# Two of five low one-hots stay on VectorE, three go to ScalarE as |distance| and Relu, and the gathers are shared out 126, 25, 174

## The chip, the cores and the metric

The kernel runs on one core of one Trainium2 chip. The metric is device time in microseconds (us); three runs of the kernel before gave a median of 4713.17 us.

## The reference

Two graph layers over 12500 nodes (128 features) and 400000 edges sorted by destination. The parts that matter here:

```python
h = jnp.maximum(_layernorm(x, axis=-1), 0.0)
x = x + _L0_gnn_ref(h, edge_index, edge_attr_16, ...)   # edge network, summed by destination
h = jnp.maximum(_layernorm(x, axis=-1), 0.0)
x = x + _L1_gnn_ref(h, edge_attr_64, ...)

# inside _L1_gnn_ref
z_node = feats_node @ Wn.T
z_src = z_node[src]
logits = z_src @ a_src + z_node[dst] @ a_dst + z_edge @ a_e
e = leaky_relu(logits, 0.2)
ex = exp(e - segment_max(e, dst)[dst])
alpha = ex / segment_sum(ex, dst)[dst]
h = segment_sum(alpha[:, None] * z_src, dst)
```

`z_src @ a_src` is one number for each source node (q below), so the kernel looks up q[src] for each edge, and needs the whole rows z_node[src] only for the last sum.

## The kernel before

Edges are handled in 625 groups of 640 (5 tiles of 128). The program is a row of blocks with a barrier of all engines between two of them. The blocks from the look-up on:

- **Look-up.** 125 strips of LOOK = 5 groups. For each group SyncE (SP) loads the low digits of the source numbers, the same row into all 128 partitions (`low_b[u]`, 160 KB, five slots). VectorE (DVE) makes the low one-hot by comparing it with the partition number (`low_one_hot`, L1128), TensorE multiplies it with the table q, which is held in three bf16 parts (15 matmuls of 128x98 for a group, L1096, "a batch"), and VectorE picks the right one of 98 columns with five instructions (`pick`, L1136). VectorE makes the one-hot of group g+2 right behind the pick of group g. A slot of `low_b` is loaded anew once its one-hot stands (L1057, L1059).
- **Rows.** The first 180 groups get their last sum in another way (the dense block). For the other 445 GpSimd (POOL) fetches the rows z[src] from memory with five indirect DMAs a group into one of GROWS = 4 buffers (`gather_group`, L1014), and another queue stores the group in a table `stage` in the order of the edges. This work is spread beside the blocks: EARLY groups in the look-up (stored from ScalarE's queue, L1080), MIDDLE in the softmax block (stored from SP, L1186), LATE in the dense block (stored from SP, L1412), and what is left in the tail (gathered and stored by POOL itself, L1684). A gather into a buffer waits until the store of four groups earlier has landed.
- **Softmax block**: logits, maxima, sums, alpha. **Dense block**: 16 rounds for the first 180 groups. **Tail**: the last sum from `stage`, group by group (L1746 matmuls), while POOL still gathers; behind its last gather POOL adds nine pieces of the dense block's result to the node table, one after the other (L1673 to L1678). A last block adds and stores the output.

Order is written out by hand; waits are on semaphores.

Of the kernel before, what the change touches and what calls it, by code (L numbers as in the profile page):

```python
# [25 lines left out]
TRING = 2 * THALF  # L26
STRIPS = 125
LOOK = 5
SOON = 3
GROWS = 4  # L30
DENSE_STRIPS = 36
EARLY = 148
MIDDLE = 25
LATE = 168
HOTS = 32
QUAD = 4

# [1 line left out]
def bass_gnn(nc, x, src, dst, src_el, dst_el, ea16, ea64, w_emb, b_emb, w_lin, b_lin, wn, we, wa, out, x_part=125):  # L39
# [71 lines left out]
    with whole:  # L111
# [905 lines left out]
        with ExitStack() as scores:  # L1017
# [5 lines left out]
            with ExitStack() as c:  # L1023
# [3 lines left out]
                gath = tensor(c, "gath", [P, GROWS, TILES, D])  # L1027
                low_b = tensor(c, "low_b", [P, LOOK, GROUP], BF16)
                low_hot = tensor(c, "low_hot", [P, LOOK, GROUP], BF16)
                high_row = tensor(c, "high_row", [P, HI])  # L1030
                picked = tensor(c, "picked", [P, LOOK, TILES, HI], BF16)
                q_nat = tensor(c, "q_nat", [HI, P])
# [5 lines left out]
                q_in, q_turned, q_chain, parts_set, look_const = (  # L1038
                    sem(c, n) for n in ("q_in", "q_turned", "q_chain", "parts_set", "look_const"))
                low_in = [sem(c, f"low_in{u}") for u in range(LOOK)]  # L1040
                low_hot_set, looked_up, look_set, src_in, flags_in = (
                    sem(c, n) for n in ("low_hot_set", "looked_up", "look_set", "src_in", "flags_in"))
                q_dst_in = sem(c, "q_dst_in")
                block = c.enter_context(nc.Block())
                low_v = lo_tab.rearrange("(g j) p -> g (j p)", j=TILES)

                @block.sync
                def _(sp):
                    sp.dma_start(q_nat[:, :], q_tab.rearrange("(h l) a -> h (l a)", h=HI)).then_inc(q_in, 16)
                    for u in range(LOOK):  # L1050
                        sp.dma_start(low_b[:, u, :], low_v[u:u + 1].to_broadcast([P, GROUP])).then_inc(low_in[u], 16)
                    sp.dma_start(src_i[:, :], src_el).then_inc(src_in, 16)
                    for k in range(6):
                        sp.dma_start(flags[:, k, :], flag_tab[k]).then_inc(flags_in, 16)
                    with sp.Fori(0, STRIPS - 1) as i:
                        for u in range(LOOK):
                            sp.wait_ge(low_hot_set, i * LOOK + (u + 1))  # L1057
                            alone(sp)
                            sp.dma_start(low_b[:, u, :], low_v[bass.ds(i * LOOK + (u + LOOK), 1)].to_broadcast([P, GROUP])  # L1059
                                         ).then_inc(low_in[u], 16)  # L1060
                    sp.wait_ge(flags_in, 96)
                    sp.wait_ge(jumps_set, 16 * x_blocks)
                    sp.dma_start(q_dst[:, :], jump[0:n_edges].rearrange("(q e) a -> q (e a)", q=STRIPS)).then_inc(q_dst_in, 16)
                    sp.wait_ge(q_dst_in, 16)
# [10 lines left out]

                @block.scalar
                def _(act):
                    for n in range(EARLY):
                        act.wait_ge(gath_in[n % GROWS], 80 * (n // GROWS + 1))
                        act.dma_start(stage[n], gath[:, n % GROWS, :, :].rearrange("p j d -> p (j d)")).then_inc(staged[n % GROWS], 16)  # L1080
                    for u in range(GROWS):
                        act.wait_ge(staged[u], 16 * ((EARLY - 1 - u) // GROWS + 1))

                @block.tensor
                def _(pe):
# [3 lines left out]
                    pe.sem_inc(look_set, LOOK)  # L1089
                    with pe.Fori(0, STRIPS) as i:  # L1090
                        for u in range(LOOK):
                            pe.wait_ge(low_hot_set, i * LOOK + (u + 1))
                            pe.wait_ge(look_set, i * LOOK + (u + 1))
                            for j in range(TILES):
                                for k in range(3):
                                    ins = pe.matmul(ps_q[u][:, j * HI:(j + 1) * HI], low_hot[:, u, j * P:(j + 1) * P],  # L1096
                                                    q_part[:, k, :], start=(k == 0), stop=(k == 2))
                            ins.then_inc(looked_up, 1)

                @block.vector  # L1100
                def _(v):
                    chain = [0]

                    def then(ins):
# [2 lines left out]
                        ins.then_inc(q_chain, 1)  # L1107
                        v.wait_ge(q_chain, chain[0])

                    v.wait_ge(src_in, 16)  # L1110
                    then(v.tensor_scalar(high_i[:, :], src_i[:, :], 7, None, ALU.arith_shift_right))
                    then(v.tensor_copy(high_e[:, :], high_i[:, :]))
# [7 lines left out]
                    then(v.tensor_copy(q_back[:, 1, :], q_part[:, 1, :]))  # L1120
                    then(v.tensor_tensor(q_rest[:, 1, :], q_rest[:, 0, :], q_back[:, 1, :], ALU.subtract))
                    v.tensor_copy(q_part[:, 2, :], q_rest[:, 1, :]).then_inc(parts_set, 1)
                    v.wait_ge(look_const, 1)

                    def low_one_hot(u, loaded):

                        v.wait_ge(low_in[u], loaded)
                        v.tensor_scalar(low_hot[:, u, :], low_b[:, u, :], row_col[:, 0:1], None, ALU.is_equal).then_inc(low_hot_set, 1)  # L1128

                    def pick(g, u):  # L1130

# [6 lines left out]
                                                         accum_out=q_src[:, bass.ds(t, 1)])  # L1138
                        ins.then_inc(look_set, 1)

                    for u in range(2):
                        low_one_hot(u, 16)
                    with v.Fori(0, STRIPS - 1) as i:
                        for u in range(LOOK):
                            pick(i * LOOK + u, u)
                            low_one_hot((u + 2) % LOOK, i * 16 + 16 * (1 + (u + 2) // LOOK))
                    for u in range(LOOK):
                        pick((STRIPS - 1) * LOOK + u, u)
                        if u + 2 < LOOK:
                            low_one_hot(u + 2, STRIPS * 16)  # L1150


# [751 lines left out]
```

## Time and profile before

| | us |
|---|---|
| median of three runs | 4713.17 (4698.64 to 4713.92) |
| profiled execution | 4710.01, its span 4708.4 |
| look-up, first pick to last pick | 1394.6 to 2390.0 |
| softmax block | 2398 to 2611 |
| dense block | 2612 to 3787 |
| tail, to POOL's last gather | 3787 to 4578 |

The span is what the profiler saw of the profiled execution. Times in rows are counted from its start. PE is TensorE's matmul, PEld its weight load, DVE VectorE, ACT ScalarE, POOL GpSimd, SP SyncE; a q behind a name is the engine's own instruction queue. PEclk or "granted clock" is TensorE's clock as a share of 2.4 GHz.

### The profile page before, as it was taken

The page shows a single profiled execution, that of the slowest core. Times are in us where ns is not written, and L with a number is a line of the kernel's source. Part 1 is how long each engine was busy: PE and PEld are TensorE (multiplying, and loading weights), DVE is VectorE, ACT ScalarE, POOL GpSimd, SP SyncE. Part 2 cuts the span into 40 slices and gives each one's busy share as a digit, 9 for nine tenths or more (in the row PEclk, how much of TensorE's full clock was granted, in tenths as well). Part 3 has the DMA queues.
Part 4 walks back from the last instruction along what each step waited for, and adds up shares of the span by engine and source line. Part 5 has one row for each costly group of instructions (what it writes and reads, how often), then busy time and mean ns, then how long its engine had stood idle before and what let it go on. Part 6 is the DMA issues. An engine that isn't in the chain of part 4 may idle for free. (4 is left out here: it accounts for less than half of the span.)

```text
span 4708.4 us, 122772 instructions
## 1 busy us (share of the span) xinstructions
PE 3463.0 (74%) x30053; PEld 2898.7 (62%) x30053; DVE 3569.0 (76%) x15234; ACT 805.3 (17%) x1961; POOL 3171.9 (67%) x3260
## 2 busy tenths in 40 slices
PE   0188888888426777777730599999999978888862
PEld 0166666666425666666620488899889967767652
DVE  4588888888428999999982588888888856666642
ACT  0033333333300000000000122222222211111110
POOL 0177777775177777777767677777777368777772
PEclk9999999998657777776655699889898899999975
DMA  2344444443236777777723544444444168888875
GB/s 106 107 139 138 138 139 138 138 139 110 72 91 184 209 210 209 210 208 210 209 86 110 154 107 107 107 107 104 109 105 107 58 213 277 280 280 282 279 222 144
DMA packets 514147, 746.53 MB, mean 159 GB/s; under 512 B 101045, under 2 KB 363306, under 8 KB 512848
## 3 DMA queue, kind: packets, MB, share of 16 engines
q1 hardware_dynamic: 278476, 396.39, 26.3%
q0 software_dynamic: 86048, 182.32, 17.4%
q10 hardware_dynamic: 149494, 166.69, 11.5%
q14 instruction: 120, 0.98, 0.1%
q8 instruction: 9, 0.15, 0.0%
HBM read 567.52 MB, written 177.38 MB: 158 GB/s over the span
## 5 line engine op out<-in xcount | busy, mean ns | idle before, releaser
L1014 POOL DMA_INDIRECT gath<-z_table,src_g x2225 | 2254.4, 1013 | 709.1 <-issue 667.2
L1096 PE MATMUL ps_q<-q_part,low_hot 128*128 128x98 bf16 x9375 | 724.4, 249 | 288.2 <-DVE low_hot L1128 275.5
L1096 PEld LDWEIGHTS ps_q<-q_part,low_hot 128*128 128x128 bf16 x9375 | 609.0, 121 | 403.7 <-DVE low_hot L1128 403.7
L1136 DVE SCALAR_TENSOR_TENSOR picked<-high_row,high_e,ps_q 128x98 bf16<-128x98 f32 x3125 | 787.9, 311 | 24.4 <-PE ps_q L1096 1.3
L1507 PE MATMUL ps_a<-high_hot,low_hot 128*128 128x98 f32 x4096 | 721.1, 331 | 31.9 <-DVE high_hot L1550 16.6
L612 POOL TENSOR_TENSOR product<-edge_f,v_edge 128x320 f32<-128x320 f32 x630 | 601.1, 973 | 207.5 <-DVE r_e L725 207.1
L1507 PEld LDWEIGHTS ps_a<-high_hot,low_hot 128*128 128x128 f32 x4096 | 634.1, 228 | 118.8 <-issue 45.4
L1550 DVE TENSOR_SCALAR high_hot<-count_row,digit_c,alpha_c 128x98 f32<-128x98 f32 x2048 | 696.4, 340 | 0.7 <-issue 0.6
L1746 PE MATMUL ps_w<-rows,hot 128*64 128x128 f32 x4500 | 586.0, 281 | 129.5 <-DVE hot L1771 67.8
L1549 DVE TENSOR_SCALAR low_hot<-count_row,digit_c 128x128 f32<-128x128 f32 x2048 | 578.7, 283 | 120.0 <-PE ps_a L1507 58.6
L687 PEld LDWEIGHTS ps_s<-hot,hid 128*65 128x65 f32 x6300 | 447.7, 139 | 347.7 <-ACT hid L625 273.7
L1746 PEld LDWEIGHTS ps_w<-rows,hot 128*64 128x64 f32 x4500 | 493.0, 139 | 178.9 <-DVE hot L1771 110.7
L712 DVE SCALAR_TENSOR_TENSOR hot<-dst_e,neg_base,cols 128x320 f32<-128x320 f32 x633 | 502.2, 794 | 121.4 <-issue 110.1
L687 PE MATMUL ps_s<-hot,hid 128*65 128x64 f32 x6300 | 487.7, 225 | 130.2 <-ACT hid L625 116.3
L678 PE MATMUL ps_u<-w_emb_x,ea 128*128 128x320 f32 x1262 | 482.2, 464 | 63.5 <-DMA ea<-in_ea 63.5
L1764 DVE SCALAR_TENSOR_TENSOR hot<-dst_e,neg_base,cols 128x320 f32<-128x320 f32 x453 | 250.4, 553 | 246.9 <-issue 246.7
L1514 PE MATMUL ps_h<-z_all,piece_a 128*128 128x128 f32 x3136 | 353.9, 276 | 0.0
L1514 PEld LDWEIGHTS ps_h<-z_all,piece_a 128*128 128x128 f32 x3136 | 352.9, 193 | 0.0
L625 ACT ACTIVATE hid<-ps_u 128x320 f32<-128x320 f32 x631 | 276.7, 438 | 443.6 <-PE ps_s L687 267.0
L1461 ACT ACTIVATE piece_a<-ps_a 128x392 f32<-128x392 f32 x512 | 252.0, 497 | 496.2 <-PE ps_a L1507 484.4
L725 DVE TENSOR_REDUCE r_e<-product 128x320 f32 (+1 forms) x630 | 297.7, 472 | 1.4 <-issue 0.2
L1128 DVE TENSOR_SCALAR low_hot<-low_b,row_col 128x640 bf16<-128x640 bf16 x625 | 242.8, 389 | 26.0 <-DMA low_b<-lo_tab 26.0
(309 smaller groups left out, 2452.1 us busy)
## 6 DMA issues: line engine op xcount, KB each, us to landing
rows<-stage SPq DMA_DIRECT2D x456, 320.0 KB, 3.9
edge_f<-in_ea ACTq DMA_DIRECT2D x636, 160.0 KB, 2.3
low_b<-lo_tab SPq DMA_DIRECT2D x625, 160.0 KB
stage<-gath SPq DMA_DIRECT2D x193, 320.0 KB
stage<-gath ACTq DMA_DIRECT2D x148, 320.0 KB
gath<-z_table,src_g POOLq DMA_INDIRECT x2225
stage<-gath POOLq DMA_DIRECT2D x104, 320.0 KB, 4.6
ea<-in_ea SPq DMA_DIRECT2D x636, 40.0 KB, 2.1
```

Of the source, the lines that this page charges most:

```text
L612: pool.tensor_tensor(product[:, u % HALF, :, :], edge_f[:, u, :, :], v_all, ALU.mult).then_inc(product_set, 1)
L678: pe.matmul(ps_u[u % 2][:, 0:TILES * H], ea[:, u, :], w_emb_x[:, :], start=True, stop=True).then_inc(embedded, 1)
L687: ins = pe.matmul(ps_s[u][0:H + 1, 0:W], hid[:, u % 2, j, :], hot[:, u, j, :], start=(j == 0), stop=(j == TILES - 1))
L712: v.scalar_tensor_tensor(out=hot[:, u], in0=dst_e[:, bass.ds(g * TILES, TILES)].unsqueeze(2).to_broadcast([P, TILES, W]), scalar=neg_base[ ...
L1014: pool.indirect_dma_start(rows[:, j, :], None, z_table, bass.IndirectOffsetOnAxis(ap=src_g[:, t:t + 1], axis=0)).then_inc(rows_in, 16)
L1096: ins = pe.matmul(ps_q[u][:, j * HI:(j + 1) * HI], low_hot[:, u, j * P:(j + 1) * P], q_part[:, k, :], start=(k == 0), stop=(k == 2))
L1136: ins = v.scalar_tensor_tensor(out=picked[:, u, j, :], in0=high_row[:, :], scalar=high_e[:, bass.ds(t, 1)], in1=ps_q[u][:, j * HI:(j + 1) ...
L1507: pe.matmul(ps_a[k // QUAD % 4][:, at:at + HI], low_hot[:, k % HOTS, :], high_hot[:, k % HOTS, :], start=True, stop=True).then_inc(piece_d ...
L1514: ins = pe.matmul(ps_h[:, 0:D], piece_a[:, h, :], z_all[:, h, :], start=(h == 0), stop=(h == HI - 1))
L1549: v.tensor_scalar(low_hot[:, k % HOTS, :], count_row[:, :], digit_c[:, 0, k:k + 1], None, ALU.is_equal)
L1550: v.tensor_scalar(high_hot[:, k % HOTS, :], count_row[:, 0:HI], digit_c[:, 1, k:k + 1], alpha_c[:, k:k + 1], ALU.is_equal, ALU.mult).then_ ...
L1746: ins = pe.matmul(ps_s[u % THALF][:, 0:D], hot[:, u, j, :], rows[:, u, j, :], start=(j == 0), stop=(j == TILES - 1))
```

## The change

In the look-up VectorE keeps the one-hots of slots 0 and 2. ScalarE makes those of slots 1, 3 and 4 in two passes: |low_b - partition| into one scratch tile, then Relu(1 - that), which is one where the distance is zero. Each pass waits for the one before. The stores of gathered rows stay on ScalarE's queue and now stand between its one-hots: store n comes behind the first strip i with n < 1.053 i - 9.7, the rest behind the last strip. Of the 445 groups of rows the look-up takes 126 (148 before), the softmax block 25 as before, the dense block 174 (168), and so the tail 120 (104).

```diff
-EARLY = 148
+EARLY = 126
 MIDDLE = 25
-LATE = 168
+LATE = 174
...
+                def wait_low_hot(eng, i, u):
+                    if u in BY_ACT:
+                        eng.wait_ge(low_a_set, i * len(BY_ACT) + (BY_ACT.index(u) + 1))
+                    else:
+                        eng.wait_ge(low_v_set, i * len(BY_DVE) + (BY_DVE.index(u) + 1))
...
                 @block.scalar
                 def _(act):
-                    for n in range(EARLY):
-                        act.wait_ge(gath_in[n % GROWS], 80 * (n // GROWS + 1))
-                        act.dma_start(stage[n], ...).then_inc(staged[n % GROWS], 16)
+                    act.wait_ge(look_const, 2)
+                    n = 0
+                    for i in range(STRIPS):
+                        for k, u in enumerate(BY_ACT):
+                            m = i * len(BY_ACT) + k
+                            act.wait_ge(low_in[u], i * 16 + 16)
+                            if m:
+                                act.wait_ge(low_a_set, m)
+                            act.activation(apart[:, :], low_b[:, u, :], ACT.Abs, bias=neg_row[:, 0:1]).then_inc(apart_set, 1)
+                            act.wait_ge(apart_set, m + 1)
+                            if i:
+                                act.wait_ge(looked_up, (i - 1) * LOOK + u + 1)
+                            act.activation(low_hot[:, u, :], apart[:, :], ACT.Relu, bias=1.0, scale=-1.0).then_inc(low_a_set, 1)
+                        while n < EARLY and (i == STRIPS - 1 or n < GATHERS_PER_LOOK * i - GATHERS_BEHIND):
+                            act.wait_ge(gath_in[n % GROWS], 80 * (n // GROWS + 1))
+                            act.dma_start(stage[n], ...).then_inc(staged[n % GROWS], 16)
+                            n += 1
...
                         for u in range(LOOK):
                             pick(i * LOOK + u, u)
-                            low_one_hot((u + 2) % LOOK, i * 16 + 16 * (1 + (u + 2) // LOOK))
+                            if (u + 2) % LOOK in BY_DVE:
+                                low_one_hot((u + 2) % LOOK, i * 16 + 16 * (1 + (u + 2) // LOOK))
```

BY_ACT is (1, 3, 4), BY_DVE (0, 2). SP's reloads and TensorE's batches wait through `wait_low_hot`.

VectorE's queue in a strip of the look-up before, from the end of the pick of slot 1 to the start of that of slot 2 (picked is the pick's output, ps_q1 and ps_q2 the sums it reads, low_hot the one-hot; ISA and REGISTER_ALU are address work):

```order
L1136 ISA
L1136 SCALAR_TENSOR_TENSOR picked,q_src<-high_row,high_e,ps_q1 128x98
L1128 TENSOR_SCALAR low_hot<-low_b,row_col 128x640 [waits low_in3]
L1132 REGISTER_ALU
L1136 ISA [waits look_set,looked_up]
L1136 SCALAR_TENSOR_TENSOR picked,q_src<-high_row,high_e,ps_q2 128x98
```

And the same place now:

```order
L1164 ISA
L1164 SCALAR_TENSOR_TENSOR picked,q_src<-high_row,high_e,ps_q1 128x98
L1160 REGISTER_ALU
L1164 ISA [waits look_set,looked_up]
L1164 SCALAR_TENSOR_TENSOR picked,q_src<-high_row,high_e,ps_q2 128x98
```

The one-hot between the picks of slots 1 and 2 is gone; so are those behind the picks of slots 2 and 4. Those behind the picks of slots 0 (for slot 2) and 3 (for slot 0 of the next strip) stay.

ScalarE's queue in the look-up before: behind the barrier stores and nothing else.

```order
L1076 UNCONDITIONAL_BRANCH [waits barrier_Pool_Activation_PE_DVE_SP_release]
L1080 DMA stage<-gath 128x640 [waits gath_in0]
L1080 DMA stage<-gath 128x640 [waits gath_in1]
L1080 DMA stage<-gath 128x640 [waits gath_in2]
L1080 DMA stage<-gath 128x640 [waits gath_in3]
```

Now, from the end of strip 10, behind which the first store stands, through strip 11:

```order
L1099 ACTIVATE apart<-low_b,neg_row 128x640 [waits low_a_set,low_in4]
L1103 ACTIVATE low_hot<-apart 128x640 [waits looked_up,apart_set]
L1106 DMA stage<-gath 128x640 [waits gath_in0]
L1099 ACTIVATE apart<-low_b,neg_row 128x640 [waits low_a_set,low_in1]
L1103 ACTIVATE low_hot<-apart 128x640 [waits looked_up,apart_set]
L1099 ACTIVATE apart<-low_b,neg_row 128x640 [waits low_a_set,low_in3]
L1103 ACTIVATE low_hot<-apart 128x640 [waits looked_up,apart_set]
L1099 ACTIVATE apart<-low_b,neg_row 128x640 [waits low_a_set,low_in4]
L1103 ACTIVATE low_hot<-apart 128x640 [waits looked_up,apart_set]
L1106 DMA stage<-gath 128x640 [waits gath_in1]
```

Eleven strips (0 to 10) of six activations stand ahead of the first store; from there on about one store stands behind each strip.

## Rows read from the trace of the kernel before

**Rows 1.** The page: span, and TensorE's clock in 40 slices

```profile
span 4708.4 us, 122772 instructions
PEclk9999999998657777776655699889898899999975
```

**Rows 2.** Busy time by stage; columns are named in its first row

```profile
core 0: us, PE busy (x) PEld busy (x) DVE busy (x) ACT busy (x) POOL busy (x), PEclk, DMA share, GB/s
1440.00:2389.00 949.00, 707.61 (x9180) 594.59 (x9180) 926.39 (x6734) 0.00 (x0) 708.93 (x740) 0.71 0.77 208
2398.00:2612.00 214.00, 16.90 (x74) 13.92 (x74) 98.52 (x55) 6.09 (x6) 171.66 (x127) 0.52 0.26 84
2612.00:3787.00 1175.00, 1109.95 (x7466) 1019.27 (x7466) 962.67 (x4394) 274.40 (x595) 827.98 (x841) 0.86 0.40 105
3787.00:4582.00 795.00, 660.34 (x4861) 539.80 (x4861) 524.82 (x1330) 119.87 (x442) 632.13 (x647) 0.97 0.85 269
```

**Rows 3.** Waits at block ends: waiter, releaser, us in total, times, longest

```profile
DVE base_next L1553 <- PEq L1153: 102.8, 1, 102.8
POOL gath L1014 <- POOLq L1023: 24.0, 1, 24.0
POOL cols L1668 <- POOLq L1351: 83.9, 1, 83.9
```

**Rows 4.** Timeline of POOL: start, us, instruction, idle before it

```profile
1439.61 1.01 POOL L1014 DMA_INDIRECT gath<-z_table,src_g  x1 [0.30 <-issue]
...
1444.69 0.94 POOL L1014 DMA_INDIRECT gath<-z_table,src_g  x1 [0.30 <-issue]
...
2373.38 0.95 POOL L1014 DMA_INDIRECT gath<-z_table,src_g  x1 [0.30 <-issue]
2398.32 3.62 POOL L1014 DMA_INDIRECT gath<-z_table,src_g  x1 [23.99 <-POOLq L1023]
...
4543.74 0.58 POOL L1684 DMA_DIRECT2D stage<-gath  x1
...
4571.38 0.59 POOL L1684 DMA_DIRECT2D stage<-gath  x1
```

**Rows 5.** The tile stage: its stores, and landing of POOL's own

```profile
L1412 SPq DMA_DIRECT2D stage<-gath x168: 327/332/14304, 2624.1 to 3704.9; - x168
L1080 ACTq DMA_DIRECT2D stage<-gath x148: 338/338/376, 1448.1 to 2377.3; - x148
L1186 SPq DMA_DIRECT2D stage<-gath x25: 332/332/368, 2418.1 to 2609.2; - x25
DMA to landing us min/median/max: 2.5/4.3/5.6
```

**Rows 6.** Timeline of VectorE at the end of the look-up's first stall, and at TensorE's fast level

```profile
1426.72 0.39 DVE L1128 TENSOR_SCALAR low_hot<-low_b,row_col 128x640 bf16<-128x640 bf16 x1 [26.00 <-DMA low_b<-lo_tab]
1427.02 0.31 DVE L1136 SCALAR_TENSOR_TENSOR picked<-high_row,high_e,ps_q 128x98 bf16<-128x98 f32 x1
...
1911.28 0.31 DVE L1136 SCALAR_TENSOR_TENSOR picked<-high_row,high_e,ps_q 128x98 bf16<-128x98 f32 x1
...
1912.47 0.38 DVE L1128 TENSOR_SCALAR low_hot<-low_b,row_col 128x640 bf16<-128x640 bf16 x1
1912.77 0.31 DVE L1136 SCALAR_TENSOR_TENSOR picked<-high_row,high_e,ps_q 128x98 bf16<-128x98 f32 x1
```

**Rows 7.** Timeline of the look-up at TensorE's slow level, and a fast batch

```profile
1900.13 0.38 DVE L1128 TENSOR_SCALAR low_hot<-low_b,row_col 128x640 bf16<-128x640 bf16 x1
1900.57 1.19 PEld L1096 LDWEIGHTS ps_q<-q_part,low_hot 128*128 128x128 bf16 x15 [0.52 <-DVE low_hot L1128]
1902.14 0.32 DVE L1136 SCALAR_TENSOR_TENSOR picked<-high_row,high_e,ps_q 128x98 bf16<-128x98 f32 x1
...
1909.93 0.70 PEld L1096 LDWEIGHTS ps_q<-q_part,low_hot 128*128 128x128 bf16 x15 [0.79 <-DVE low_hot L1128]
```

**Rows 8.** Activations in other blocks: ns min/median/max, first and last start, shapes

```profile
L625 ACT ACTIVATE hid<-ps_u x631: 418/439/442, 211.6 to 1151.7; 128x320 f32<-128x320 f32 x158
L1461 ACT ACTIVATE piece_a<-ps_a x512: 491/497/517, 2646.4 to 3754.8; 128x392 f32<-128x392 f32 x171
```

**Rows 9.** The tail: POOL's stores in 200 us, and busy times around 4540 us

```profile
L1684 POOL DMA_DIRECT2D stage<-gath x28: 578/586/598, 4294.5 to 4492.8; - x28
4520.00:4540.00 20.00, 17.59 (x132) 14.44 (x132) 13.91 (x36) 3.12 (x13) 15.72 (x18) 1.00 0.71 231
4540.00:4560.00 20.00, 8.20 (x34) 6.53 (x33) 5.50 (x14) 1.01 (x4) 15.73 (x18) 0.56 0.48 145
```

More of the change, by code:

```diff
@@ L28 @@
 LOOK = 5
+BY_ACT = (1, 3, 4)
+BY_DVE = (0, 2)
+GATHERS_PER_LOOK = 1.053
+GATHERS_BEHIND = 9.7
 SOON = 3
@@ L1029, in bass_gnn @@
                 low_hot = tensor(c, "low_hot", [P, LOOK, GROUP], BF16)
+                apart = tensor(c, "apart", [P, GROUP], BF16)
+                neg_row = tensor(c, "neg_row", [P, 1])
                 high_row = tensor(c, "high_row", [P, HI])
@@ L1040, in bass_gnn @@
                 low_in = [sem(c, f"low_in{u}") for u in range(LOOK)]
-                low_hot_set, looked_up, look_set, src_in, flags_in = (
-                    sem(c, n) for n in ("low_hot_set", "looked_up", "look_set", "src_in", "flags_in"))
+                low_v_set, low_a_set, apart_set, looked_up, look_set, src_in, flags_in = (
+                    sem(c, n) for n in ("low_v_set", "low_a_set", "apart_set", "looked_up", "look_set", "src_in", "flags_in"))
                 q_dst_in = sem(c, "q_dst_in")
@@ L1056, in _ @@
                         for u in range(LOOK):
-                            sp.wait_ge(low_hot_set, i * LOOK + (u + 1))
+                            wait_low_hot(sp, i, u)
                             alone(sp)
@@ L1077, in _ @@
                 def _(act):
-                    for n in range(EARLY):
-                        act.wait_ge(gath_in[n % GROWS], 80 * (n // GROWS + 1))
-                        act.dma_start(stage[n], gath[:, n % GROWS, :, :].rearrange("p j d -> p (j d)")).then_inc(staged[n % GROWS], 16)
+                    act.wait_ge(look_const, 2)
[13 more added lines that the diff above has]
+                            act.wait_ge(gath_in[n % GROWS], 80 * (n // GROWS + 1))
+                            act.dma_start(stage[n], gath[:, n % GROWS, :, :].rearrange("p j d -> p (j d)")).then_inc(staged[n % GROWS], 16)
+                            n += 1
                     for u in range(GROWS):
@@ L1091, in _ @@
                         for u in range(LOOK):
-                            pe.wait_ge(low_hot_set, i * LOOK + (u + 1))
+                            wait_low_hot(pe, i, u)
                             pe.wait_ge(look_set, i * LOOK + (u + 1))
@@ L1108, in then @@
                         v.wait_ge(q_chain, chain[0])
+                    v.tensor_scalar(neg_row[:, :], row_col[:, :], -1.0, None, ALU.mult).then_inc(look_const, 1)
                     v.wait_ge(src_in, 16)
@@ L1122, in _ @@
                     v.tensor_copy(q_part[:, 2, :], q_rest[:, 1, :]).then_inc(parts_set, 1)
-                    v.wait_ge(look_const, 1)
+                    v.wait_ge(look_const, 2)
                     def low_one_hot(u, loaded):
                         v.wait_ge(low_in[u], loaded)
-                        v.tensor_scalar(low_hot[:, u, :], low_b[:, u, :], row_col[:, 0:1], None, ALU.is_equal).then_inc(low_hot_set, 1)
+                        v.tensor_scalar(low_hot[:, u, :], low_b[:, u, :], row_col[:, 0:1], None, ALU.is_equal).then_inc(low_v_set, 1)
                     def pick(g, u):
@@ L1139, in pick @@
                         ins.then_inc(look_set, 1)
-                    for u in range(2):
+                    for u in BY_DVE[:1]:
                         low_one_hot(u, 16)
@@ L1145, in _ @@
                             pick(i * LOOK + u, u)
-                            low_one_hot((u + 2) % LOOK, i * 16 + 16 * (1 + (u + 2) // LOOK))
+                            if (u + 2) % LOOK in BY_DVE:
+                                low_one_hot((u + 2) % LOOK, i * 16 + 16 * (1 + (u + 2) // LOOK))
                     for u in range(LOOK):
                         pick((STRIPS - 1) * LOOK + u, u)
-                        if u + 2 < LOOK:
+                        if u + 2 in BY_DVE:
                             low_one_hot(u + 2, STRIPS * 16)
```

## Prediction

> **What bounds the kernel now.** I read the page first: TensorE's clock [rows 1] stands near 0.7 in the slices of the look-up and near 1 in the tail. Then the busy times by stage [rows 2]. In the look-up VectorE is busy 926 of 949 us, so VectorE sets its pace. In the softmax block no engine computes for more than half of the time, and VectorE waits 102.8 us at the block's end [rows 3]: its arithmetic is done long before the block is, and what comes last is SP's store of POOL's 25th gather, at 2609.2 [rows 5]. In the dense block TensorE is busy 1110 of 1175 us and POOL stands idle for the last 83.9 us [rows 3]. In the tail POOL issues from the start to 4578 without a pause worth the name (632 busy of 795 us, the rest is the 0.30 us between two DMAs), and behind its last gather come the nine pieces and the barrier.
>
> So there are two chains in turn. VectorE sets the look-up; POOL's 445 gathers set the softmax block and the tail. A gather group that leaves the look-up is free only where POOL now idles.
>
> **The look-up strip, with TensorE at its fast level (2.4 GHz).** From pick to pick 1912.77 - 1911.28 = 1.49 us a group, of it 1912.77 - 1912.47 = 0.30 for the one-hot and 1.19 for the pick [rows 6]: 7.45 us a strip. After: 5 x 1.19 + 2 x 0.30 = 6.55 us. TensorE, 0.70 us a batch [rows 7], fits.
>
> **At the slow level (1.2 GHz)** the sum is another. From the start of a one-hot to the pick that uses it pass 1902.14 - 1900.13 = 2.01 us (0.44 to TensorE's start, 1.57 for the batch) [rows 7]. Before, VectorE has 0.30 + 1.19 + 0.30 = 1.79 us of work in between, so it waits 0.22 us in every second group, some 8.0 us a strip. After, between VectorE's own one-hot for slot 2 and its pick stand only 0.30 + 1.19 = 1.49 us, as the one-hot that lay there went to ScalarE: 0.52 us of wait, and again for slot 0. With some 0.06 us where TensorE has just finished slot 3, a strip takes 6.55 + 1.04 + 0.06 = 7.65 us. Not 1.45 us are saved there but 0.35.
>
> The granted clock of 0.71 [rows 2] is a mix of the two levels, about 0.42 of the time fast. The strip before is by that mix 7.75 us; 124 of them end at 2389, as the trace shows. After, the strip depends on the mix: all fast 6.55, the same mix as now 1 / (0.58/7.65 + 0.42/6.55) = 7.15. No row shows which. For more fast time: TensorE gets its batches closer together (slots 0 and 1, then 2, 3 and 4, without a wait between), and where it waits little, in the dense block and the tail, the clock is 0.86 and 0.97 [rows 2]. I take 0.15 of the time slow: 1 / (0.15/7.65 + 0.85/6.55) = 6.69 us, nearer to the all-fast bound. The Trainium skill (TensorE: Matmul & The Clock Gate, Part 1) says that the throttled clock is the default and activity releases it; by that rule the denser batches raise the clock, and if they held it all the time the strip would be 6.55.
>
> **ScalarE.** From 439 ns for 320 elements and 497 for 392 [rows 8] follow 0.81 ns an element, so 0.70 us for 640. Six passes, each with some 0.1 us for the semaphore (my estimate; the 0.44 us from a one-hot of 0.38 to its batch shows 0.06), are 4.8 us, with a store's 0.34 [rows 5] 5.2 us a strip: below 6.55, so ScalarE hides. Queued behind its waits are its own next one-hots; each is made nearly a strip ahead of its batch (it needs only the same slot's last batch done), so 3 or 4 us late cost nothing. The Trainium skill (ScalarE: Activation LUTs, Rules for kernel authors) speaks against the change: relu and the like belong on VectorE, up to about three times faster in bf16. The trace's 0.38 us of VectorE against my two passes of 0.70 us agrees, but ScalarE computes nothing in this stage [rows 2]. By the same page an activation of 640 with a bias column takes about 0.81 us, an estimate that makes 5.9 us of the six passes and the store, still under 6.55.
>
> **When the look-up block ends.** Not VectorE ends it but the stores and POOL. Strip 1's first pick starts at 1427.02 + 1.19 + 0.30 = 1428.5 [rows 6] (the stall on the loads before it stays), strip i at 1428.5 + 6.69 (i - 1). Store 0 stands behind ScalarE's strip 10; I put it 2.5 us into that strip, after the reload of low_b and two passes each for slots 3 and 4. So 1488.7 + 2.5 = 1491, landed 4.3 us later [rows 5]: 1495.5. Gather 4 needs it and would else have started at 1439.6 + 4 x 6.32 = 1465: POOL newly loses some 30 us. (6.32 us is the pace now: 2374.3 - 1439.6 over 148 [rows 4].) From there a store comes every 6.69/1.053 = 6.35 us, about POOL's own pace. Store 120 stands behind strip 124: 1428.5 + 123 x 6.69 + 2.5 + 4.3 = 2258. It frees the buffer for gather 124; two gathers 12.6, landing 2.5 (1445.6 to 1448.1 [rows 4, 5]), last store and barrier some 6: the softmax block starts at 2280 where it started at 2398.3 [rows 4]. That is -118 us. One tenth of a us in the strip is 12.3 us here.
>
> SP's last load (q_dst) stood 16 us ahead of the barrier; it is issued once strip 123's one-hots stand, at about 1428.5 + 122 x 6.69 + 3 = 2248, landed 2264, so it hides.
>
> **Softmax block**: same 25 gathers, same POOL pace: 0. **Dense block**: six gathers more, 6 x 6.43 = 39 us (3704.9 - 2624.1 over 168 [rows 5]), hide in POOL's 83.9 us of idle: 0; with that cover gone they would cost up to 39.
>
> **Tail**: 16 groups more on the engine that sets its end. The last groups take (4571.38 - 4543.74)/4 = 6.91 us each [rows 4]; where the tail's loads compete it is (4492.8 - 4294.5)/27 = 7.34 [rows 9]. TensorE falls from 17.6 to 8.2 us busy in 20 at 4540 [rows 9]: there the sums have caught up with POOL and wait for it, so the 16 come at the lower price: 16 x 6.91 = +111, less about 2 as the catching up comes some 30 us (4 groups) earlier: +109.
>
> **Sum**: -118 + 109 = -9 us. The profiled execution's 4710.0 (span 4708.4, 1.6 around it) is 3 us below the median of the runs; I set the forecast between, at 4703 us.
>
> **Bounds.** Strip of 6.55: POOL's pace rules from gather 4 on, 1494 + 1 + 122 x 6.32 + 8 = 2274, -124 + 109 = -15. If POOL also drops to its plain 0.95 + 0.30 us a DMA [rows 4], 6.25 a group, as fewer one-hots of VectorE lie beside it: another -8, -23. Strip of 7.65: 2398, 0 + 109 = +109. Break-even is a strip of 6.77.
>
> **Rivals.**
> 1. *TensorE's clock keeps its mix* (slower). The place is VectorE's wait for slots 2 and 0; the price 0.52 us each at the slow level. Strip 7.15, block end 2336, -62 + 109 = +47: 4757 us. It decides from a strip of 6.77 us, that is from about 0.24 of the time at the slow level. For it: the mix of 0.71 is the mean over 949 us in which VectorE never paused [rows 2], so a busy VectorE alone does not hold the level. Against it: batches come 14% closer.
> 2. *The reload loop.* A slot is free only after Relu, then SP, the load, Abs, Relu: with 1.6 us of passes a load may take 4.9 us. Nothing shows its landing; before, the loop had over 7 us and never waited. The DMA engines go from 0.77 [rows 2] to about 0.83. With 5.6 us the strip is 7.2: +50, 4760 us.
> 3. *Half mix*, strip 6.8 to 6.95: +4 to +22, 4714 to 4732.
> 4. *POOL relieved*, -23: 4688 us.
>
> **Chances.** Forecast (strip 6.55 to 6.75) 0.50; rival 1 0.15; rival 2 0.07; rival 3 0.20; rival 4 0.08. A measurement of this kernel tells about 0.3% (14 us) from no change. The forecast's cases run from -15 to -2, so I count 0.29 of it as faster and 0.21 as same; rival 3 gives 0.12 same and 0.08 slower. Faster 0.37, same 0.33, slower 0.30. The range reaches from rival 4 to rivals 1 and 2: 4686 to 4762; the forecast's own is 4694 to 4712.
>
> **What would show it.** In the profile after: picks from pick to pick 1.19 us where no one-hot stands between; at slow level a wait of VectorE for TensorE of about 0.5 us ahead of slots 0 and 2, none at the fast level; the look-up's granted clock above 0.85 (0.71 would make rival 1 right); ScalarE some 600 us busy in it; POOL idle some 30 us before its 21st indirect DMA, its block end near 2280; the softmax block unchanged at 213 us; POOL's idle at the dense block's end down from 84 to about 45 us; the tail 109 us longer. Wrong would be the forecast if ScalarE or a load sets the strip, or if the tail's end isn't POOL's.

## The result, and the profile after

| | before | after |
|---|---|---|
| median of six runs each, us | 4714.58 (4698.64 to 4717.2) | 4740.42 (4733.1 to 4747.31) |
| ratio, 95% interval | | 1.0061 (1.0044 to 1.0078) |
| profiled execution, us | 4710.01 | 4746.28 |

The changed kernel is 0.6% slower, where the prediction had 9 us less. The profiled executions stand 36 us apart and the medians 26: the profiled run of before took 5 us less than the median of its kernel, that of after 6 us more. The account below is made between the two profiles, so it has to come to 36.

The page of the changed kernel begins with the span and has TensorE's clock in 40 slices:

```profile
span 4744.6 us, 124035 instructions
PEclk9999999998668998998556888888888999999555
```

The look-up fills slices 12 to 18 here and 12 to 19 before. Its digits are 8 and 9, where they were 6 and 7 [rows 1]. The busy times by stage, of after:

```profile
core 0: us, PE busy (x) PEld busy (x) DVE busy (x) ACT busy (x) POOL busy (x), PEclk, DMA share, GB/s
1440.00:2280.00 840.00, 514.29 (x9150) 466.33 (x9148) 816.78 (x6351) 571.03 (x730) 588.34 (x620) 0.91 0.76 215
2302.00:2515.00 213.00, 17.19 (x74) 14.28 (x74) 99.08 (x55) 6.53 (x6) 169.97 (x125) 0.52 0.26 85
2516.00:3697.00 1181.00, 1119.43 (x7466) 1034.79 (x7466) 965.11 (x4394) 273.68 (x595) 855.08 (x871) 0.85 0.41 108
3697.00:4618.00 921.00, 690.99 (x4861) 565.45 (x4861) 527.07 (x1331) 119.41 (x442) 733.28 (x743) 0.87 0.78 244
```

VectorE is still busy nearly all of the look-up (817 of 840 us), ScalarE now 571, and the granted clock is 0.91, where it was 0.71 [rows 2]. The tail's clock fell from 0.97 to 0.87, and two windows of after show where:

```profile
4360.00:4380.00 20.00, 17.97 (x138) 14.81 (x137) 14.34 (x37) 3.51 (x13) 16.04 (x16) 1.00 0.91 279
4400.00:4420.00 20.00, 6.96 (x30) 5.94 (x31) 3.73 (x9) 0.54 (x2) 15.43 (x19) 0.50 0.46 136
```

At 4400 the sums have caught up with POOL. TensorE works 7 of 20 us, as it did only from 4540 on before [rows 9]. From there on the stage is POOL's alone for 200 us, where it was for 40.

POOL's timeline shows the block borders; its first instruction in a block stands behind the barrier:

```profile
1494.86 0.94 POOL L1018 DMA_INDIRECT gath<-z_table,src_g  x1 [30.14 <-DMA stage<-gath]
...
2286.41 0.94 POOL L1018 DMA_INDIRECT gath<-z_table,src_g  x1 [8.22 <-DMA stage<-gath]
...
2303.49 3.61 POOL L1018 DMA_INDIRECT gath<-z_table,src_g  x1 [4.90 <-POOLq L1027]
...
3696.69 0.42 POOL L1697 IOTA cols<- 128x320 f32 x1 [53.58 <-POOLq L1380]
...
3702.59 0.96 POOL L1018 DMA_INDIRECT gath<-z_table,src_g  x1 [0.15 <-issue]
...
4612.60 0.94 POOL L1018 DMA_INDIRECT gath<-z_table,src_g  x1 [0.30 <-issue]
```

The first row is the 21st indirect DMA of the look-up, gather 4, which waited 30.14 us for store 0. The block's end follows a wait of 8.22 us for a late store. At the dense block's end POOL is idle for 53.58 us (83.9 before [rows 3]). Between these borders the two profiles differ so:

| from border to border of POOL's chain | before | after | difference | forecast |
|---|---|---|---|---|
| end of the look-up block | 2398.3 | 2303.5 | -94.8 | -118 |
| softmax block | 214.1 | 212.8 | -1.3 | 0 |
| dense block, to the tail's first gather | 1180.7 | 1186.3 | +5.6 | 0 |
| tail, first to last gather | 785.1 | 911.0 | +125.9 | +109 |
| rest | 130.2 | 131.1 | +0.9 | 0 |
| sum | | | +36.3 | -9 |

So 45 us are missed: 23 in the look-up, 17 in the tail, 5 elsewhere (most of it in the dense block).

The waits of after between 1440 and 2290 (who waited for whom, us in total, times, longest):

```profile
ACT apart L1099 <- DMA low_b<-lo_tab: 239.6, 210, 4.2
...
POOL gath L1018 <- DMA stage<-gath: 83.2, 47, 30.1
...
PE ps_q L1123 <- ACT low_hot L1103: 25.0, 47, 1.3
DVE picked L1164 <- PE ps_q L1123: 21.7, 44, 0.9
```

Two things stand here. POOL waits 83 us for stores, 30 of them in the stall that was foreseen, the other 53 spread over 46 waits. And VectorE's waits for TensorE come to only 22 us in 850, by this view.

ScalarE's two passes (ns min/median/max, first and last start):

```profile
L1099 ACT ACTIVATE apart<-low_b,neg_row x375: 827/828/830, 1377.3 to 2275.1; 128x640 bf16<-128x640 bf16 x188
L1103 ACT ACTIVATE low_hot<-apart x375: 736/737/739, 1378.2 to 2276.0; 128x640 bf16<-128x640 bf16 x188
```

The span of VectorE's picks, and three places of its timeline:

```profile
L1164 DVE SCALAR_TENSOR_TENSOR picked<-high_row,high_e,ps_q x3125: 296/313/320, 1392.6 to 2278.7; 128x98 bf16<-128x98 f32 x196
```

```profile
1426.78 0.32 DVE L1164 SCALAR_TENSOR_TENSOR picked<-high_row,high_e,ps_q 128x98 bf16<-128x98 f32 x1 [0.51 <-PE ps_q L1123]
...
1899.75 0.31 DVE L1164 SCALAR_TENSOR_TENSOR picked<-high_row,high_e,ps_q 128x98 bf16<-128x98 f32 x1
1899.99 0.31 DVE L1164 SCALAR_TENSOR_TENSOR picked<-high_row,high_e,ps_q 128x98 bf16<-128x98 f32 x1
...
1902.42 0.32 DVE L1164 SCALAR_TENSOR_TENSOR picked<-high_row,high_e,ps_q 128x98 bf16<-128x98 f32 x1
1902.70 0.32 DVE L1164 SCALAR_TENSOR_TENSOR picked<-high_row,high_e,ps_q 128x98 bf16<-128x98 f32 x1
...
1902.94 0.31 DVE L1164 SCALAR_TENSOR_TENSOR picked<-high_row,high_e,ps_q 128x98 bf16<-128x98 f32 x1
```

The strip is (2279.0 - 1426.8)/124 = 6.87 us, not 6.69 (2279.0 is the end of the last pick). Within a group the five picks start 0.24 us apart (1902.94 - 1902.70). The group changes without a one-hot in between at three places of a strip: ahead of slots 2, 3 and 0. Ahead of slot 0 the step is 0.28 us here (1902.70 - 1902.42), ahead of slot 3 it is 0.24 (1899.99 - 1899.75), as within a group. The view's idle times do not count the 0.03 or 0.04 us between these, since the picks are 0.31 us long and overlap. A wait that short is found from start to start, not in the view of waits.

Taken over all strips from the sixth on, the means from start to start, in us, are these. Fast and slow are the granted clock at that pick, 1.00 or 0.50; the slow level had 23, 22 and 16 of about 120 strips.

| step of VectorE's picks | mean | clock fast | clock slow |
|---|---|---|---|
| ahead of slot 2 | 0.376 | 0.269 | 0.830 |
| ahead of slot 3 | 0.255 | 0.248 | 0.290 |
| ahead of slot 0 | 0.339 | 0.275 | 0.754 |

The strip's length, wherever the clock was 1.00 from its start to its end, is 6.67 us in the mean, where the prediction had 6.55.

### The profile page after: what moved, and what is told of

The parts are those of the page before. It is cut to its first block and busy times, and to the rows that moved or that the text cites. A ratio compares the mean times of both kernels' runs of the same rounds, so it can differ in the third digit from the quotient of the medians.

```text
span 4744.6 us, 124035 instructions
## 1 busy us (share of the span) xinstructions
PE 3298.6 (70%) x30053; PEld 2808.2 (59%) x30053; DVE 3464.2 (73%) x14860; ACT 1390.5 (29%) x2711; POOL 3183.9 (67%) x3276
## 5 line engine op out<-in xcount | busy, mean ns | idle before, releaser
L1164 DVE SCALAR_TENSOR_TENSOR picked<-high_row,high_e,ps_q 128x98 bf16<-128x98 f32 x3125 | 772.3, 312 | 25.4 <-PE ps_q L1123 24.9
L1123 PE MATMUL ps_q<-q_part,low_hot 128*128 128x98 bf16 x9375 | 530.9, 219 | 371.0 <-DVE low_hot L1156 339.8
L1775 PE MATMUL ps_w<-rows,hot 128*64 128x128 f32 x4500 | 612.1, 289 | 227.2 <-DMA rows<-stage 141.7
L1123 PEld LDWEIGHTS ps_q<-q_part,low_hot 128*128 128x128 bf16 x9375 | 481.8, 105 | 420.3 <-DVE picked L1164 345.8
L1536 PEld LDWEIGHTS ps_a<-high_hot,low_hot 128*128 128x128 f32 x4096 | 646.7, 233 | 108.0 <-issue 38.8
L1775 PEld LDWEIGHTS ps_w<-rows,hot 128*64 128x64 f32 x4500 | 514.8, 144 | 278.0 <-issue 182.1
L1099 ACT ACTIVATE apart<-low_b,neg_row 128x640 bf16<-128x640 bf16 x375 | 310.5, 828 | 351.4 <-DMA low_b<-lo_tab 335.4
L1754 ACT ACTIVATE window<-ps_w 64x128 f32<-64x128 f32 x450 | 121.6, 270 | 828.0 <-PE ps_w L1775 827.1
```

What stands on the lines that cost most here:

```text
L1164: ins = v.scalar_tensor_tensor(out=picked[:, u, j, :], in0=high_row[:, :], scalar=high_e[:, bass.ds(t, 1)], in1=ps_q[u][:, j * HI:(j + 1) ...
L1536: pe.matmul(ps_a[k // QUAD % 4][:, at:at + HI], low_hot[:, k % HOTS, :], high_hot[:, k % HOTS, :], start=True, stop=True).then_inc(piece_d ...
L1775: ins = pe.matmul(ps_s[u % THALF][:, 0:D], hot[:, u, j, :], rows[:, u, j, :], start=(j == 0), stop=(j == TILES - 1))
```

## The experiments

In the expectations theory P is the account by POOL's chain: POOL's gathers and their stores end the look-up block, the softmax block and the tail, so the time is read at POOL's borders. Ratios are against the kernel before, run beside it: 4715.01 us (e1 to e4), 4716.64 (e5 to e8) and 4714.13 (e9 and e10).

### The shares alone

The kernel before with the shares of the changed one:

```diff
-EARLY = 148
+EARLY = 126
-LATE = 168
+LATE = 174
```

> The kernel before with the new shares alone (126, 25, 174; its look-up unchanged). Theory P (POOL's gathers are the chain; a group moved to the tail costs its full price there): the look-up block still ends near 2398, POOL only idles there some 165 us instead of 24; the tail takes 16 groups more. At 6.91 us each that is +109 us (4824 us); at the 126 us by which the changed kernel's tail grew it is +126 us (4840 us). Theory V (the longer tail of the changed kernel is its own, not the shares'): well under +100 us. The trace also shows whether the first 90 groups of the tail are slower (7.82 us as in the changed kernel) or as before (7.62 us).

4828.49 us, ratio 1.0241 (1.0224 to 1.0258), +113 us. POOL's timeline:

```profile
2395.40 3.62 POOL L1014 DMA_INDIRECT gath<-z_table,src_g  x1 [159.85 <-POOLq L1023]
...
4687.37 0.94 POOL L1014 DMA_INDIRECT gath<-z_table,src_g  x1 [0.30 <-issue]
```

With 22 gathers fewer the border stays at 2395, since VectorE sets it, and POOL stands idle for 160 us. The tail, from 3792.65 to 4688.3, is 895.7 us, 110.6 longer than before. The term +109 for 16 more groups is confirmed, and the tail of the changed kernel (911.0) is 15 us longer than the same 120 groups here.

### The one-hots alone

The changed kernel with the shares of before, and stores placed earlier so that 148 fit:

```diff
-GATHERS_PER_LOOK = 1.053
-GATHERS_BEHIND = 9.7
+GATHERS_PER_LOOK = 1.09
+GATHERS_BEHIND = 5.0
-EARLY = 126
+EARLY = 148
-LATE = 174
+LATE = 168
```

> The changed kernel's look-up with the shares of before (148, 25, 168) and its stores in step with the gathers (store n behind the first strip with n < 1.09 i - 5, the rest behind the last). Theory P: 148 gathers at 6.27 us from 1440 end at 2368, so the block ends near 2380 although VectorE is done near 2279; the rest is as before: -16 to -20 us against before (4696 us). Theory V (VectorE's shorter look-up counts in full): -95 to -110 us (4610 us).

4706.96 us, ratio 0.9984 (0.9975 to 0.9994), -8 us; I had expected 4696. VectorE's picks and POOL's border:

```profile
L1164 DVE SCALAR_TENSOR_TENSOR picked<-high_row,high_e,ps_q x3125: 296/311/319, 1396.2 to 2277.4; 128x98 bf16<-128x98 f32 x196
```

```profile
2378.12 3.62 POOL L1018 DMA_INDIRECT gath<-z_table,src_g  x1 [4.85 <-POOLq L1027]
```

VectorE makes its last pick at 2277, 112 us earlier than before, and the block ends only 20 us earlier, because 148 gathers at POOL's pace last until then. The 20 us are POOL's idle of 24.0 us [rows 3], of which 4.85 are left. Four fifths of VectorE's gain bring nothing. Of the 20 us the tail takes back some: its stores run from 3795.0 to 4576.1, 781.1 us, against 766.5 before for the same 104 groups.

### The stores sooner

The changed kernel with the two constants of the stores alone; store 0 moves from behind strip 10 to behind strip 5:

```diff
-GATHERS_PER_LOOK = 1.053
-GATHERS_BEHIND = 9.7
+GATHERS_PER_LOOK = 1.09
+GATHERS_BEHIND = 5.0
```

> The changed kernel, store n behind the first strip with n < 1.09 i - 5 instead of 1.053 i - 9.7. Theory P: POOL's 83 us of waiting for stores in the look-up go, its 126 gathers end near 2235; now VectorE's last pick ends the block, near 2285 against 2303: -18 us against the changed kernel (4722 us), no more, because the strip stays at 6.87 us. Rival (late stores are the whole of the missing gain): -60 us or more. If ScalarE now waits for gathers, the strip gets longer and nothing is gained.

4725.03 us, ratio 1.0021 (1.0011 to 1.0031), so 15.4 us less than the changed kernel's 4740.42 by the medians. In its trace the block's border is

```profile
2282.05 3.62 POOL L1018 DMA_INDIRECT gath<-z_table,src_g  x1 [50.24 <-POOLq L1027]
```

The border came 21.4 us earlier (2303.49 to 2282.05). POOL's waiting now stands at the end of the block, not in front of stores, and it is VectorE's last pick that ends the block. That pick ended 5 us earlier as well (2274.0 against 2279.0, strips of 6.84 us against 6.87), so the late stores cost some 16 of the 21 us. I had expected 18 us less, and 15.4 came. POOL's idle at the dense block's end rose to 62.3 us.

### Reload released by the first pass

SP reloads a slot of `low_b` for ScalarE's slots once Abs has read it, not once Relu has written the one-hot:

```diff
-                            wait_low_hot(sp, i, u)
+                            if u in BY_ACT:
+                                sp.wait_ge(apart_set, i * len(BY_ACT) + (BY_ACT.index(u) + 1))
+                            else:
+                                wait_low_hot(sp, i, u)
```

> The changed kernel, SP reloads ScalarE's slots of low_b once the distance pass has read them, not after Relu. Theory R (the reload loop holds the strip at 6.87 us): ScalarE's 240 us of waits for low_b shrink and the strip falls towards 6.7 us, -20 us (4720 us). Theory D (VectorE's own work and its waits for TensorE at the slow level make the 6.87 us): the strip stays within 0.03 us and the time within 5 us of the changed kernel (4740 us).

4741.39 us, ratio 1.0059 (1.0043 to 1.0076): the changed kernel's time. The picks end at

```profile
L1167 DVE SCALAR_TENSOR_TENSOR picked<-high_row,high_e,ps_q x3125: 296/312/320, 1397.0 to 2280.4; 128x98 bf16<-128x98 f32 x196
```

The first stall ended 6 us later in this execution (1433.0), so the strip is (2280.7 - 1433.0)/124 = 6.84 us. That is what e2 and e3 show too (6.84 both), without this edit. Three loads of five may leave up to 0.74 us earlier, and ScalarE's waits for loads only fell from 240 to 232 us. So this run alone is a weak test of the reload loop (rival 2). The stronger one is the next run: there the same loop keeps up with a strip of 6.59 us, so it does not set 6.87.

### One of three parts of q

TensorE multiplies each one-hot with one of the three bf16 parts of q: 5 matmuls a group instead of 15.

```diff
-                                for k in range(3):
+                                for k in range(1):
...
-                                                    q_part[:, k, :], start=(k == 0), stop=(k == 2))
+                                                    q_part[:, k, :], start=True, stop=True)
```

> The changed kernel with one of the three bf16 parts of q in the look-up (5 matmuls a group instead of 15; two thirds of the look-up's products are left out). A batch is then short at either level of the clock, so VectorE never waits for TensorE. By my account of the strip (6.55 us of work, 0.10 us because a pick right behind a pick starts 30 ns later, 0.17 us of waits for slow batches, the rest longer one-hots) it falls from 6.87 to about 6.70 us; stores in step with strips bring the block's end 20 us earlier: 4720 us. If the strip stays at 6.85 the waits were not TensorE's; if it falls to 6.55 the 30 ns were waits too.

4708.7 us, ratio 0.9986 (0.9975 to 0.9997), where I had expected 4720. The kernel leaves out two thirds of the look-up's products. The strip is (2245.1 - 1427.7)/124 = 6.59 us. The cost of VectorE's picks, out of the view that groups instructions by line (busy, mean ns, idle before them), here and then in the changed kernel:

```profile
L1164 DVE SCALAR_TENSOR_TENSOR picked<-high_row,high_e,ps_q 128x98 bf16<-128x98 f32 x3035 | 737.3, 306 | 0.5 <-PE ps_q L1123 0.2
```

```profile
L1164 DVE SCALAR_TENSOR_TENSOR picked<-high_row,high_e,ps_q 128x98 bf16<-128x98 f32 x3021 | 746.5, 312 | 21.9 <-PE ps_q L1123 21.4
```

and the busy times of the look-up here:

```profile
1440.00:2240.00 800.00, 315.07 (x3035) 235.08 (x3035) 799.48 (x6313) 569.20 (x728) 582.17 (x614) 0.50 0.77 223
```

VectorE is busy 799.5 of 800 us, and the strip is 6.59 where the sum of its own instructions had given 6.55. I had expected 6.70, as I took 0.03 us between two groups for VectorE's own. It was waiting too. From start to start the steps ahead of slots 2, 3 and 0 are 0.238, 0.238 and 0.243 us here, against 0.376, 0.255 and 0.339 in the changed kernel. These three make 0.25 of the 0.28 us between 6.87 and 6.59, and they are VectorE's waits for batches: 0.14, 0.02 and 0.10 us a strip. With the clock fast they are 0.03, 0.01 and 0.03 us each time, 0.06 us of the mean strip; with it slow 0.59, 0.05 and 0.51, some 0.19 of the mean strip. What 6.59 has above the bare sum of 6.55 is no wait for a batch: about one one-hot in four lasts longer than the usual 0.38 us (up to 0.62) and holds up the next pick, 0.06 us a strip here and 0.07 in the changed kernel. (The parts of the 6.55 are rounded up a little.) ScalarE, with the same 728 passes and stores, hides behind 6.59 as well.

The clock is the surprise of this run. TensorE's matmuls are busy 315 of 800 us and the granted clock is 0.50, its level of 1.2 GHz. With three times the matmuls it was 0.91.

### More in the dense block

The kernel before with 13 more groups in the dense block, taken from the tail:

```diff
-LATE = 168
+LATE = 181
```

> The kernel before with LATE 181 instead of 168 and nothing else; the tail keeps 91 groups. Theory P (POOL's gathers are the chain and only its idle 84 us at the end of the dense block is free room): 13 groups x 6.45 us fill that idle, the dense block ends at most a few us later, and the tail is 13 x 6.9 to 7.3 us shorter, -90 us (4624 us), if the sums over 445 groups, some 750 us, are then done no later than POOL's pieces. Rival: the tail is bound by its sums or the dense block by POOL's extra work beside TensorE: -40 us or less.

4643.61 us, ratio 0.9837 (0.9817 to 0.9857), -73 us. POOL at the dense block's end:

```profile
3795.55 0.42 POOL L1668 IOTA cols<- 128x320 f32 x1 [10.66 <-POOLq L1351]
...
3801.44 0.96 POOL L1014 DMA_INDIRECT gath<-z_table,src_g  x1 [0.15 <-issue]
```

POOL's idle of 83.9 us shrank to 10.7, the block took 10 us longer (1190.5 us against 1180.7), and 13 groups left the tail. I had expected -90, 13 times 6.91. POOL's last store came 80 us earlier (4581.3 to 4501.2), but the profiled execution only 66 us (4710.01 to 4644.24). The remaining 14 us lie behind POOL's last store, in the nine pieces that POOL adds one after the other. The second and the ninth of them, before and here:

```profile
4602.03 1.66 POOL L1678 DMA_INDIRECT x_table<-piece_h,piece_i  x1 [3.37 <-DMA piece_i<-idx_tab]
...
4658.33 1.63 POOL L1678 DMA_INDIRECT x_table<-piece_h,piece_i  x1 [2.53 <-DMA piece_i<-idx_tab]
```

```profile
4523.13 1.75 POOL L1678 DMA_INDIRECT x_table<-piece_h,piece_i  x1 [3.76 <-DMA piece_i<-idx_tab]
...
4591.68 1.63 POOL L1678 DMA_INDIRECT x_table<-piece_h,piece_i  x1 [2.60 <-DMA piece_i<-idx_tab]
```

Seven pieces take (4658.33 - 4602.03)/7 = 8.04 us each before, and (4591.68 - 4523.13)/7 = 9.79 us here. Before, the sums had caught up with POOL and ended at 4604, so most pieces had the DMA engines nearly to themselves. Here the sums still load rows at full pace (at 4540 the DMA share is 0.74 and TensorE busy 17.8 of 20 us) and end at 4575, so the loads of the pieces wait longer. The other traces go the same way: in e9 below the sums run until 56 us behind POOL's last store and a piece takes 9.13 us; here it is 73 us and 9.79, and in the other ten it is 20 to 22 us and 7.98 to 8.19. That the traffic is the reason is read from these traces; no run took it away by itself.

### New shares and one-hots

The changed kernel with the sooner stores (1.09, 5.0), EARLY 132, LATE 182:

```diff
-EARLY = 126
+EARLY = 132
-LATE = 174
+LATE = 182
```

> The changed kernel's look-up with stores in step (n < 1.09 i - 5) and shares 132, 25, 182: POOL's idle used up in the look-up and in the dense block. Theory P: look-up block 117 us shorter, dense block the same, tail 106 groups (+14 us), plus the some 15 us by which the tail runs slower in every kernel with ScalarE's one-hots so far: -88 us (4627 us), no better than the new dense share alone without any change of the one-hots. Theory V (the look-up's gain adds to the share's): -180 us.

4642.43 us, ratio 0.9835 (0.9815 to 0.9855). I had expected 4627. It is no better than the kernel before with LATE 181, so with these shares the one-hots bring nothing. The border of the look-up is at 2289.51. POOL idles 17.0 us ahead of it and 9.3 us at the dense block's end, so both idle places are small. But its tail has 106 groups where the kernel with LATE 181 has 91, and 15 groups at 6.91 us are 104 us, which eats the 108 us that the border comes earlier.

### The best of both

The one-hots with EARLY 148 (POOL never idle in the look-up) and LATE 181:

```diff
-EARLY = 126
+EARLY = 148
-LATE = 174
+LATE = 181
```

(with 1.09 and 5.0 as above)

> The changed kernel's one-hots with shares 148, 25, 181 and stores in step (n < 1.09 i - 5). Theory P: POOL's chain as in the kernel before with LATE 181 (4644 us), less the 20 us by which the look-up block ended sooner in the run of the one-hots with the old shares, plus the 12 to 17 us of the slower tail: 4636 us, within 10 us of it. Theory V: the shorter look-up is now worth its 100 us, since the tail has fewer groups: 4540 us.

4626.32 us, ratio 0.981 (0.9793 to 0.9826), -88 us and the fastest kernel of this study; I had expected 4636. Its look-up, from the view of busy times:

```profile
1440.00:2280.00 840.00, 503.41 (x9169) 453.37 (x9166) 819.48 (x6372) 572.58 (x732) 634.87 (x668) 0.93 0.77 223
```

POOL is busy 635 us there, where it was 588 in the changed kernel, and its border lies at 2376.85, 21 us ahead of that of the kernel with LATE 181 alone (2397.93). So the one-hots are worth some 15 to 17 us once POOL's two idle places are filled, with 148 gathers in the look-up and not with 126.

### Two looks at the longer tail

Its first 90 groups took POOL 703.5 us in the changed kernel and 686.0 before, with the same instructions. The kernel before with five 1-column activations behind each of the 148 stores of ScalarE, to make its program longer, and the tile that these write, but nothing else:

```diff
+                        for k in range(5):
+                            act.activation(apart[:, 5 * n + k:5 * n + k + 1], ident[:, 0:1], ACT.Abs)
```

> The kernel before with five one-column activations behind each of ScalarE's 148 stores in the look-up: as many instructions more on ScalarE as the one-hots add, no work. It asks for the slower tail: the first 90 groups of the tail take 686 us on POOL in the kernels with the old look-up and 698 to 704 us in those with ScalarE's one-hots, at the same shares too. Theory L (the larger program, its place in memory): the placebo's tail shows about 700 us too and the time rises by 10 to 15 us. Theory T (something in the one-hots themselves or the times at which blocks start): 686 us and no change, 4715 us.

4713.89 us, ratio 0.9996 (0.9984 to 1.0007), the first 90 groups 685.7 us. So 740 instructions more on ScalarE do not slow the tail. The change adds about twice as many to ScalarE's trace (9,503 records against 8,028, waits included), so its full length was not tried.

The kernel before with the changed kernel's new tiles and semaphores, each used once:

```diff
+                apart = tensor(c, "apart", [P, GROUP], BF16)
+                neg_row = tensor(c, "neg_row", [P, 1])
+                low_a_set, apart_set = sem(c, "low_a_set"), sem(c, "apart_set")
...
+                    v.tensor_scalar(neg_row[:, :], row_col[:, :], -1.0, None, ALU.mult).then_inc(apart_set, 1)
+                    v.tensor_copy(apart[:, 0:1], row_col[:, :]).then_inc(low_a_set, 1)
```

> The kernel before with the changed kernel's two extra tiles and one more semaphore than it (two beside the old one), each used once in the look-up, and no other change. It asks again for the slower tail: if where semaphores or tiles lie makes it, the first 90 groups of the tail take about 700 us on POOL; if not, 686 us as in the kernel before, and the time is 4715 us.

4716.0 us, ratio 1.0005 (0.9995 to 1.0015), the first 90 groups 685.0 us. These tiles and semaphores are not the cause either. Over all kernels, one trace each, the 90 groups took 685 to 686 us where the look-up is the old one (before, e1, e8, e10) or 688.5 (e5), and 696 to 704 where ScalarE makes one-hots (the changed kernel 703.5, e2 701.4, e3 700.9, e4 697.7, e6 702.1, e7 696.0, e9 697.0). In 180 us of the tail POOL's own rows are these, of before from 4200 and of after from 4110 on:

```profile
L1014 POOL DMA_INDIRECT gath<-z_table,src_g x124 | 130.3, 1051 | 37.8 <-issue 34.4 <-DMA stage<-gath 3.4
```

```profile
L1018 POOL DMA_INDIRECT gath<-z_table,src_g x121 | 130.4, 1077 | 36.9 <-issue 35.1 <-DMA stage<-gath 1.8
```

The one DMA takes 1077 ns instead of 1051, and it is not that POOL waits more. Something else moves with it: the sums run faster. In 600 us from the tail's first gather TensorE starts 3,571 of their matmuls in the changed kernel (3703 to 4303, 279 GB/s over the DMA engines) and 3,499 in e1, which has the same shares (3793 to 4393, 277 GB/s). The sums catch up with POOL some 680 us into the tail here and 720 in e1. So the DMA engines move hardly more in sum, while the sums get their rows sooner and POOL's gathers take longer. It is so in all kernels with ScalarE's one-hots (3,530 to 3,571 matmuls against 3,483 to 3,507). What tips it, these runs do not tell.

## Why the prediction was wrong, step by step

- **The strip** is the step that failed first. It was put at 6.69 us and measured 6.87; 123 strips make 22 of the 23 us missed in the look-up. The mix of clock levels was nearly right: granted 0.91 is 0.18 of the time slow, where 0.15 was taken, and the prediction's own formula with 0.18 gives 1 / (0.18/7.65 + 0.82/6.55) = 6.72. The term that was mis-sized most is the strip at the fast level, 6.55 us. It was summed from VectorE's instructions at their usual length, without any wait, and measured 6.67: the waits ahead of slots 2, 3 and 0, which were put at nothing, and one-hots that now and then take longer. With 6.67 in its place the formula gives 6.83. The waits at the slow level were sized well, 0.59, 0.05 and 0.51 us ahead of slots 2, 3 and 0 where 0.52, 0.06 and 0.52 were forecast. They are a part of the 0.04 us that is left; the rest was not separated.
- **What the strip turns into** was right: 0.18 us above the forecast passes to the border over the stores. The wait at gather 4 was 30.14 us against about 30. But a store now came every 6.87/1.053 = 6.52 us, slower than POOL gathers, so POOL waited all through the block (83 us, not 30). By e3 the late stores cost some 16 us; that is the part which was the change's own placing, not VectorE's limit.
- **ScalarE hides**: right. It was 571 us busy against some 600 forecast. Its passes took 828 and 737 ns, not 700. The Trainium skill (ScalarE: Activation LUTs, What ACT_TABLE_LOAD costs) says 280 ns plus 0.833 ns a column with a pointer bias and 186 ns plus the same with constants, an estimate of 813 and 719 ns for 640 columns; the traces agree to 2 and 3%. It was the better price than the 0.70 us of the sum, and changes no term of it. (By the prediction's own terms six such passes and the store are 5.8 us, not 5.9.)
- **The reload loop** (rival 2): wrong, as e7 shows and e4 does not contradict. **Rival 1** (the clock keeps its mix): wrong, 0.91 and not 0.71. (It begins, by the formula, at 0.23 of the time slow, not at 0.24.) The Trainium skill (TensorE: Matmul & The Clock Gate, Part 1: The HAM clock gate) says the throttled clock is the default and activity releases it; the look-up's 0.71 to 0.91 as the same batches come closer, and 0.50 with a third of the matmuls, agree. **Rival 3** named the strip that came, 6.8 to 6.95 us, but by another mechanism: it takes 0.26 to 0.40 of the time slow, and 0.18 was measured. Its +4 to +22 fell short by what the tail and the dense block took. **Rival 4**: POOL's own pace was as that rival had it, 6.25 us a group (588.34/620 us a DMA and 0.30 between two, five times) after 6.29, but waits for stores covered it.
- **Softmax block** at 0: right (-1.3). **Dense block** at 0: off by +5.6. The extra gathers fitted into POOL's idle time (83.9 to 53.6 us; forecast 45), so they are not its cause; TensorE is busy 1119 us in it, 1110 before [rows 2]. The kernel before shows as much without any change in this block: in e10 it took 1187.5 us. So the 5.6 us need no cause in the change.
- **The tail** at +109: the mechanism was right and e1 measured +110.6. What was left out is a further 15 to 17 us which the one-hot kernels lose in the tail, at the same 104 groups too (e2, +14.6). It goes with sums that run 1 to 2% faster beside the gathers. Its cause is open: not the shares (e1), nor these tiles or semaphores (e10), and 740 instructions more on ScalarE do not bring it (e8).
- **The sum**. -9 became +36 by +23 (look-up), +17 (tail) and +5. The time lay inside the range. The break-even of 6.77 us of strip, which the prediction gave as the point from which the change loses, was passed by 0.10 us. At 12.3 us per tenth that alone turns the gain into a loss.

## What to carry to other kernels

Before another engine is relieved, find the chain that ends the block and how long the engine in it idles. Here VectorE's strip fell by 11%, and the gain went to a gather engine that had none of it free (e2: 112 us of VectorE, 20 of the block). Moving work into existing idle time paid without any new code: 13 groups into the dense block's 84 us of idle brought 73 us, and the one-hots a further 15 on top of that. A sum of an engine's own instructions is a lower bound: add the hand-over per batch from start-to-start times, at each clock level.

## What was unexpected on the chip

- The pieces behind the last gather cost 8.0 us each when the sums had caught up, and 9.8 us when these still loaded rows: over seven steps of this chain of small dependent DMAs 12 of the 80 us that POOL gained were given back.
- The granted clock of the look-up was 0.71, then 0.91 with the same matmuls in a strip 11% shorter, and 0.50 with a third of them (315 of 800 us busy).
- The tail's indirect DMAs took 1077 ns instead of 1051 and its first 90 groups 17.5 us longer, although the one-hots that differ ended 1,400 us earlier, while the sums beside them ran 2% faster. Not explained.
- An Abs pass with a pointer bias over 640 bf16 took 828 ns, the Relu pass with constants 737.
